# A four-stage strided convolution tower with pooling, attention and experts: the quadratic step, the pixels' load and the rows moved, three output banks and another order at the end of the rounds

**Trace summary.** One profiled execution on the slowest core, in us unless ns is written; L12 is line 12 of the kernel. 1 busy time (PEld: TensorE's weight loads), 2 busy tenths in 40 slices (PEclk: granted clock), 3 DMA queues, 4 the chain that ended last, 5 costly groups with the idle time before them and its releaser, 6 DMA issues.

```text
span 1104.8 us, 16086 instructions
## 1 busy us (share of the span) xinstructions
PE 1019.2 (92%) x5066; PEld 788.6 (71%) x5066; DVE 734.3 (66%) x1637; ACT 616.1 (56%) x1163; POOL 343.2 (31%) x764
## 2 busy tenths in 40 slices
PE   4299998999998999999999998889999999889998
PEld 3177767778766777767777776567777777678886
DVE  5657777677786677786667676754434555599982
ACT  2245666556576566567566657554344433466665
POOL 1522253222243222343223311103000503287841
PEclk9599999999999999999999999999999999899998
DMA  2513246223245323346322320212000000122322
GB/s 66 158 30 79 51 127 155 59 60 96 72 132 140 69 59 87 88 116 173 97 59 68 98 68 16 62 40 101 1 1 1 2 1 1 43 64 71 83 74 59
DMA packets 63203, 78.09 MB, mean 71 GB/s; under 512 B 16795, under 2 KB 45502, under 8 KB 60622
## 3 DMA queue, kind: packets, MB, share of 16 engines
q1 hardware_dynamic: 57474, 59.63, 19.3%
q0 software_dynamic: 5120, 17.31, 6.6%
q10 hardware_dynamic: 524, 0.12, 0.1%
HBM read 54.51 MB, written 13.93 MB: 62 GB/s over the span
## 4 chain that ended last, share of the span: by engine, by line
PE 60%; DVE 17%; issue 7%; ACT 6%; DMA 6%; POOL 3%; SPq 1%; ACTq 0%; DVEq 0%; POOLq 0%
PE bank L1029 22%; PE bank L1435 17%; PE bank L1054 5%; DMA RB<-roots 4%; PE bank L1011 3%; DVE N L851 3%; DVE A L870 3%; PE bank L1079 2%; PE bank L1887 2%; ACT AF L672 2%; PE bank L996 1%; PE bank L1448 1%; DVE ps L798 1%; DVE A L841 1%; DVE A L872 1%
## 5 line engine op out<-in xcount | busy, mean ns | idle before, releaser
L1029 PE MATMUL bank<-A,wc 128*128 128x512 f32 x1536 | 406.7, 399 | 1.9 <-DVE A L841 1.9
L1029 PEld LDWEIGHTS bank<-A,wc 128*128 128x128 f32 x1536 | 286.2, 189 | 78.8 <-issue 15.5
L841 DVE SCALAR_TENSOR_TENSOR A<-bank,A 128x512 fp32r<-128x512 f32 x256 | 171.3, 684 | 120.3 <-ACT A L640 118.7
L640 ACT ACTIVATE A<-bank 128x512 fp32r<-128x512 f32 x256 | 149.3, 596 | 99.0 <-PE bank L1011 95.7
L1435 PE MATMUL bank<-A,R 128*128 128x512 f32 x768 | 183.5, 393 | 3.5 <-ACT Y L1349 2.6
L1054 PE MATMUL bank<-A,wc 128*128 128x512 f32 x576 | 155.4, 405 | 28.0 <-DVE A L872 24.1
L1435 PEld LDWEIGHTS bank<-A,R 128*128 128x128 f32 x768 | 143.4, 188 | 39.8 <-ACT Y L1349 4.7
L1054 PEld LDWEIGHTS bank<-A,wc 128*128 128x128 f32 x576 | 106.7, 190 | 63.9 <-DVE A L872 36.2
L1011 PE MATMUL bank<-R,W 128*128 128x512 f32 x256 | 101.1, 399 | 24.6 <-DMA R<-scratch 24.6
L651 ACT ACTIVATE Y<-bank,bc 128x512 f32<-128x512 f32 x112 | 76.7, 685 | 72.6 <-PE bank L1029 49.9
L1349 ACT ACTIVATE Y<-bank,cols 128x512 f32<-128x512 f32 x64 | 44.0, 687 | 110.3 <-PE bank L1435 110.3
(11 more groups left out here) (150 smaller groups left out, 1298.5 us busy)
## 6 DMA issues: line engine op xcount, KB each, us to landing
RB<-roots SPq DMA_DIRECT2D x112, 256.0 KB, 3.9
scratch<-S SPq DMA_DIRECT2D x44, 256.0 KB, 2.5
R<-scratch POOLq DMA_DIRECT2D x64, 176.0 KB, 3.5
GW<-wx SPq DMA_DIRECT2D x64, 129.0 KB, 2.2
R<-scratch POOLq DMA_DIRECT2D x64, 88.0 KB, 3.8
xs<-in_xpad SPq DMA_DIRECT2D x4, 642.5 KB, 7.2
wx<-in_wr SPq DMA_DIRECT2D x1, 2064.0 KB
out<-O SPq DMA_DIRECT2D x16, 128.0 KB, 2.2
```

What stands on the lines that cost most here:

```text
L640: nc.scalar.activation(A0[:, slot, 0, r, 1:T1 + 1], P0[r][:, :], ACT.Relu).then_inc(h0_high, 1)
L841: nc.vector.scalar_tensor_tensor(A0[:, slot, 1, r, 1:T1 + 1], P0[r][:, :], 0.0, A0[:, slot, 0, r, 1:T1 + 1].bitcast(F32), ALU.max, ALU.sub ...
L1029: mm = nc.tensor.matmul(conv_bank(g, s)[:, :], wc1[:, w, tap, :], A0[:, s % 2, x, r, o:o + T1], start=(n == 0), stop=(n == 23))
```

**Old kernel.**

| what | value |
|---|---|
| time, median of 3 runs | 1109.93 us (1108.43 to 1110.53) |
| profiled execution: its own time, its span | 1106.62 us, 1104.8 us |
| TensorE busy | 1019.2 us, 92% of the span |
| VectorE, ScalarE, GpSimd busy | 734.3, 616.1, 343.2 us |
| TensorE idle before `conv2` and `conv3` (L1054), ended by the remainder (L872) | 24.1 us, 24 times |
| TensorE idle at the first load of `R`, before the rounds | 24.1 us |
| pixels' load `xs`: size, issue to landing | 642.5 KB, 7.2 us |

**Task.**

```python
h = relu(cnorm(conv(x, conv0_w, conv0_b, 5, 3), n0_w, n0_b))   # 64 x 128 x 2048
h = relu(cnorm(conv(h, conv1_w, conv1_b, 4, 2), n1_w, n1_b))   # 64 x 128 x 512
h = relu(cnorm(conv(h, conv2_w, conv2_b, 2, 1), n2_w, n2_b))   # 64 x 128 x 256
h = relu(cnorm(conv(h, conv3_w, conv3_b, 2, 1), n3_w, n3_b))   # 64 x 128 x 128
f = transpose(h, (0, 2, 1))
z = gelu(f @ mlp_w1 + mlp_b1)
z = gelu(z @ mlp_w2 + mlp_b2)
imp = sigmoid((z @ mlp_w3 + mlp_b3)[..., 0]) + TEMP            # then normalised, summed up along time
out = relu(cnorm(pooled(imp, f), n4_w, n4_b))
out = out + attention(layernorm(out))
out = out + experts(layernorm(out))
```

**Patch.** In the rounds the second `quadratic` step stands one place later in VectorE's loop, behind the split of the sixth tile. The pixels' load stands at the end of SyncE's round, behind all seven wide loads. The eleven rows of a set stand at four places as 3, 2, 3 and 3, where they stood at five as 2, 2, 2, 2 and 3. From `conv3` of round 15 on the results rotate through three banks (5, 6, 3), so that a convolution waits for the one three before it. The rounded parts of the perceptron's second weights are made by GpSimd, after the last `conv0`, and no longer by ScalarE. ScalarE's order in rounds 15, 16 and 17 and the counts of perceptron steps pulled on VectorE and TensorE are others.

```diff
 # SyncE, step(g)
             wides(0, 3)
-            if g % SET_GROUPS == SET_GROUPS - 1 and set_at(g) + 1 < NSETS:
-                load_x(set_at(g) + 1)
             rows(2)
             wides(3, 5)
             rows(3)
             wides(5, 7)
             rows(4)
+            if g % SET_GROUPS == SET_GROUPS - 1 and set_at(g) + 1 < NSETS:
+                load_x(set_at(g) + 1)
 # GpSimd, step(g)
+            if has(g, "conv1") and not has(g, "next"):
+                pool.wait_ge(mlp_in, 32)
+                pool.wait_ge(conv0_done, B * 4)
+                for k in range(KC):
+                    nc.gpsimd.tensor_copy(W2[:, 0, k, :], raw2[:, k, :]).then_inc(s.w2_high, 1)
             for n in range(len(norms)):
                 borders(g, n, norms[n])
 # ScalarE
-        def w2_high_part(k):
-            if k == 0:
-                act.wait_ge(mlp_in, 32)
-                act.wait_ge(conv0_done, (B - 1) * 4)
-            nc.scalar.activation(W2[:, 0, k, :], raw2[:, k, :], ACT.Copy).then_inc(s.w2_high, 1)
...
-                    order = relus[:4] + centres[:1] + ahead[:2] + relus[4:5] + ahead[2:3] + relus[5:6] + ahead[3:] + relus[6:] \
-                        + [gelu_ahead] + centres[1:2] + [gelu_ahead] + centres[2:3] + [gelu_ahead] + centres[3:] + [gelu_ahead]
+                    order = relus[:4] + centres[:1] + relus[4:6] + [gelu_ahead] + centres[1:2] + [gelu_ahead] + relus[6:] \
+                        + centres[2:3] + [gelu_ahead] + centres[3:] + [gelu_ahead]
             elif g == NG:
-                order = [gelu_ahead] * 3 + relus[:5] + [gelu_ahead] + relus[5:] + centres + [gelu_ahead]
+                order = [gelu_ahead] * 4 + relus + centres + [gelu_ahead]
             elif g == NG + 1:
-                order = [gelu_ahead] * 3 + relus[:2] + [gelu_ahead] + relus[2:] + centres + [gelu_ahead]
+                order = [gelu_ahead] * 4 + relus + [gelu_ahead] + centres
 # VectorE, step(g)
             else:
-                pull(ahead_steps, 3)
+                pull(ahead_steps, 6 if g < LAST else 3)
...
-                if n in (1, 4) and step_at(g, 2 + n // 4):
+                if n in (1, 5) and step_at(g, 2 + n // 4):
                     quadratic(step_at(g, 2 + n // 4))
...
                         w2_low_part(n - 4)
+                        pull(ahead_steps, 2 if n == 4 else 1)
             for m in rows_at(g, 4):
                 scale(m)
-            if NG - 1 <= g < LAST:
-                pull(ahead_steps, 5)
+            if NG <= g < LAST:
+                pull(ahead_steps, 2)
 # TensorE, step(g)
                 variances(g - 1, 1 - par)
-                pull(ahead_steps, 15 if g == NG else 14)
+                pull(ahead_steps, 17 if g == NG else 16)
...
             elif conv1_on:
-                pull(ahead_steps, 2)
+                pull(ahead_steps, 3)
                 conv3(g, {})
                 conv2(g, 0, {})
                 pull(ahead_steps, 1)
                 conv2(g, 1, {})
-                pull(ahead_steps, 1)
 # TensorE, the perceptron's logits(i)
             if i == 0:
-                pe.wait_ge(y_done, convs_before(NG + 1))
+                pe.wait_ge(y_done, FIRST_WIDE)
 # banks, and where the rows stand
+FIRST_WIDE = convs_before(NG - 1) + GS
+
 def conv_bank_of(g, n):
-    return 2 + (convs_before(g) + n) % 2
+    at = convs_before(g) + n
+    return 2 + at % 2 if at < FIRST_WIDE else (5, 6, 3)[(at - FIRST_WIDE) % 3]

 def left_before(g, n):
-    return max(convs_before(g) + n - 1, 0)
+    at = convs_before(g) + n
+    if at < FIRST_WIDE:
+        return max(at - 1, 0)
+    return (0, 0, at - 3)[at - FIRST_WIDE] if at < FIRST_WIDE + 3 else at - 2

-ROWS_AT = {(2, 2): (0, 1), (2, 3): (2, 3), (2, 4): (4, 5), (3, 0): (6, 7), (3, 1): (8, 9, 10)}
+ROWS_AT = {(2, 2): (0, 1, 2), (2, 4): (3, 4), (3, 0): (5, 6, 7), (3, 1): (8, 9, 10)}
```

More of the change, by code:

```diff
@@ L722, in step @@
             if conv1:
-                ahead = [lambda r=r: relu0(g * 4 + 4, 0, r) for r in range(4)] if has(g, "next") else \
-                    [lambda k=k: w2_high_part(k) for k in range(KC)]
+                ahead = [lambda r=r: relu0(g * 4 + 4, 0, r) for r in range(4)] if has(g, "next") else []
             if conv1:
```

**After the run.** Run time went down by 1.0%.

The changed kernel takes 1098.68 us (median, 1097.14 to 1099.74) against 1109.18 us for the kernel before in the same comparison: ratio 0.9896, 95% interval 0.9878 to 0.9915, so 10.5 us faster. The profiled execution took 1099.18 us, 7.4 us less than the profiled one before, which with 1106.62 us was itself 2.6 us under its median.

A forecast was written before the change was run, and what follows sets the result against it. TensorE, busy 92% of the span, was taken as the bound; load 5, quadratic step 6.5, rows 2 and end 3.5 us made 17, less 3 for new waits, about 14: 1096 us, 1088 to 1106 in 8 cases of 10.

The forecast's parts named there:

- the two main terms: Pixels' load behind the wide loads in rounds 3 and 7, about 5 us; quadratic step behind the split, about 6.5 us.
- one term: Rows taken from just before the normalisation: shorter waits in three sets, about 2 us together.
- The main cause: the pixels' load behind the wide loads.: Rounds 3 and 7: the load no longer delays the wide loads; about 0.5 us stays, 2.4 us twice, about 5 us.
- The quadratic step behind the last needed split: Last conv2: its 1.55 us wait for the step goes in four or five rounds, about 6.5 us.
- The rows at four places: Just before the normalisation: fewer rows shorten waits like the 0.78 us, in three sets about 2 us together.
- The step that failed: Rows moved from just before the normalisation shorten waits there, about 2 us over three sets.
- The end of the rounds: Three windows idling 10.8 us: three banks and more perceptron steps remove waits, 3.5 us taken.
- The chain over roots, store and wide loads: End of the rounds: this chain stays, so only 3.5 us of 10.8 us idle is taken.
- What was taken off for new waits: Whole kernel: 3 us taken off the 17 us for what comes back in new waits.
- The strongest way to the other side: Later pixels' load misses next round's first transposition, about 7 us twice; GpSimd's copies hold round 15's conv3, 3 us: 1113 us.

**Why the prediction was right in its total, and not in its parts.**

The forecast was 14 us off, to 1096 us; the change took off 10.5, to 1098.68. The direction, the bound (TensorE, waiting before the later convolutions) and the two main terms were right, but their sizes were not, and one term had the wrong sign. That the total came near is partly luck: the load gave 4.7 us more than its term, the quadratic step, the rows and the end gave less than theirs, and 3 us were taken off for nothing named.

**The main cause: the pixels' load behind the wide loads.** It was put at 5 us, from the waits before one convolution in rounds 3 and 7. With that move alone the kernel took 1099.8 us against 1109.5, 9.7 us less, ratio 0.9916. The mechanism was right: a transfer of 642.5 KB ahead of the wide loads of the normalisation on the same queue. The size was short for three reasons. The wait before the convolution went whole, 2.85 and 2.98 us in the two rounds, where the forecast left 0.5 of each. The load also delayed the rows of the first convolution on another queue (7.7 us to landing in place of 3.9), so that TensorE waited at `conv0` too, 0.49 us in the one trace that the prediction read. And in some executions TensorE's granted clock fell to 0.50 behind these waits, so that matmuls ran longer: the two load rounds cost 6.8 us in that one trace, where the clock did not fall, and 9.3, 10.1 and 12.6 us in the traces of three other kernels with the load in its old place, where it did; the mean of the four is 9.7. The trace that was read came from a run of 1106.62 us, 3 us under the median. A time read from one trace of a varying kernel is that run's price.

**The quadratic step behind the last needed split** was put at 6.5 us for four or five rounds of 1.55 each. Alone it gave 3.8 us (1105.69 against 1109.5). The mechanism was right; the term was mis-sized by counting a wait as removed whole. The convolution keeps about 0.4 us behind the split, as in every plain round, so four rounds give 1.15 us each, 4.6. What the step then delays, the next clip's remainders, cost nothing, as expected.

**The rows at four places** were to give 2 us by leaving less work ahead of the normalisation. Alone they made the kernel slower, 1111.77 against 1109.5 us. The step that failed looked at VectorE's queue and not at the ring of four places that holds the rows until they are stored. Five of a set's eleven rows now run back to back over a round's end; ScalarE waits 0.63, 0.65 and 1.02 us in the three sets for the store of an earlier row ahead of the next round's relu, and with it the reciprocals and roots come later. With five places in the ring and nothing else changed the changed kernel took 1094.6 us, and with the rows put back 1094.57. Those waits for the store are then gone; in the traces the fifth place gives back 1.8 of the 3.1 us that the rows cost, so a part of this cost may have another cause, which was not taken apart.

**The end of the rounds** was put at 3.5 us and alone gave 2.2. Three banks did remove the wait for ScalarE's emptying in round 15 (2.65 us, with the clock lower behind it: twelve matmuls took 4.41 us, and 3.06 after), but in its place stands one of 1.73 us for VectorE's remainder. Counted to the variances behind it, the round idled 3.31 us before and 3.08 after; most of the 1.6 us that it gained in these traces (41.08 us before, 39.50 after) is the time at the lower clock. And TensorE got ahead of the gelu. Behind round 17 it now waits 2.55 us for the second layer's first gelu, which stands behind a root and a table load on ScalarE; the granted clock of that stretch is 0.90, and a row of 36 matmuls takes 10.12 us against 8.54 in round 17. The chain over roots, store and wide loads stayed, as forecast.

**What was taken off for new waits**, 3 us, stood for nothing named; it came close to what the rows cost, about 3 us by the ratios, which the forecast had counted as a gain.

The strongest way to the other side did not come. Moved behind the wide loads, the pixels' load was issued at 345.88 us in round 7 (with that move alone) and the first transposition that needs it stood at 361.42, 15.5 us later, with no wait. And GpSimd's four copies of the weights, 2.46 us together, were done before the first borders were due.

The ratios of the three gaining parts multiply to 0.9868 and the kernel with just these three measured 0.9868 (0.9849 to 0.9887): within that interval they do not hinder each other, and the rows make the difference to the 0.9896 of the change.

**What to carry to other kernels.**

Put a large transfer that nobody needs soon behind the small ones that the critical engine waits for, and look for its price on every queue that moves data at that time, not only on its own. When work is moved closer together, count the places of every ring it passes through, down to the store that frees a place. When a wait is removed, compare with the same wait in a plain round: behind the quadratic step that much stayed, 0.4 us. And read the price of a wait in more than one trace where the runs of a kernel spread.

**What the runs showed of the hardware.**

A wait of TensorE can cost more than its length, and not in every execution. In round 15 the same wait for ScalarE's emptying was followed by twelve matmuls in 4.41 us in the kernel before and in 3.02 us with the quadratic step alone moved.

```profile
671.75 4.41 PE L1054 MATMUL bank<-A,wc 128*128 128x512 f32 x12 [2.65 <-ACT sq L653]
```

```profile
669.36 3.02 PE L1054 MATMUL bank<-A,wc 128*128 128x512 f32 x12 [2.65 <-ACT sq L653]
```

From 672 to 675 us the granted clock was 0.54 in the first and 1.00 in the second. In round 7, with the pixels' load in its old place, a wait of 2.98 us left the clock at 1.00 in the kernel before, while with the quadratic step alone moved it fell behind a single wait of 3.05 us (three matmuls in 1.65 us, 0.98 in the kernel before), and with the end of the rounds alone changed behind one of 2.08 us (three matmuls in 1.49 us, 0.87 in the kernel before), to 0.50, the 1.2 GHz level. So in these runs the length of a wait does not settle whether the clock falls; what does was not shown.

```profile
354.49 1.65 PE L1054 MATMUL bank<-A,wc 128*128 128x512 f32 x3 [3.05 <-DVE A L872]
```

The kernel with the load alone moved spread over 2.7 us in 6 runs, the kernel before over 9.9 in 29. That the clock behind the load makes this spread was not shown: two kernels with the load moved and the rows put back, or with the ring of five, spread over 5.4 us in 4 runs and 6.0 in 5.

GpSimd's copies slowed VectorE, though no semaphore ties them. The timeline of GpSimd and VectorE in round 15 of the changed kernel:

```profile
650.84 2.46 POOL L594 CAST R<-raw 128x512 fp32r<-128x512 f32 x4
...
651.96 0.87 DVE L868 CAST A<-AF 128x512 fp32r<-128x512 f32 x1 [1.36 <-ACT AF L677]
652.86 0.98 DVE L870 TENSOR_TENSOR A<-AF,A 128x512 fp32r<-128x512 f32 x1
653.76 0.42 DVE L868 CAST A<-AF 128x512 fp32r<-128x512 f32 x1
```

The same two instructions in the kernel before, where no copies run on GpSimd:

```profile
657.83 0.43 DVE L870 CAST A<-AF 128x512 fp32r<-128x512 f32 x1 [1.35 <-ACT AF L672]
658.29 0.69 DVE L872 TENSOR_TENSOR A<-AF,A 128x512 fp32r<-128x512 f32 x1
```

While the copies run, the cast takes 0.87 us in place of 0.43 and the remainder 0.98 in place of 0.69; after them the cast takes 0.42. The Trainium skill, SBUF — State Buffer, section SBUF: two separate sides, says that the two engines share one pair of ports, which one of them holds for a whole instruction; the longer times agree.
